# Attention scores over all 128 rows with padded queries, and maxima issued further ahead

**Profiler page.** How to read it: one execution, slowest core, us unless ns; L and a number is a source line. 1 busy time by engine, 2 the same in 40 slices (tenths; PEclk the granted TensorE clock), 3 DMA queues, 4 the chain that set the end, 5 groups by cost and what they waited for, 6 DMA issues and landing times.

```text
span 242.2 us, 3118 instructions; the slowest of 8 cores (235.1 to 242.2 us)
## 1 busy us (share of the span) xinstructions
PE 203.5 (84%) x1160; PEld 125.9 (52%) x1160; DVE 137.4 (57%) x291; ACT 104.3 (43%) x162; POOL 50.4 (21%) x58
## 2 busy tenths in 40 slices
PE   0489799997995798999678959887899799999981
PEld 0487556764431366555323313222247699999951
DVE  0057797647551456987635535661405778778651
ACT  2078513032520344346733335654365576454353
POOL 6000000010216061313099700092140000000000
PEclk9999999999999999999958976997699999999999
DMA  6999999999998596749900000000000000000002
GB/s 130 276 330 336 309 330 337 345 329 257 298 299 311 172 350 224 189 143 132 115 0 1 0 6 0 1 2 0 0 3 0 0 3 0 3 1 1 3 0 87
DMA packets 8456, 32.22 MB, mean 133 GB/s; under 512 B 1296, under 2 KB 2488, under 8 KB 5880
## 3 DMA queue, kind: packets, MB, share of 16 engines
q1 hardware_dynamic: 7688, 31.02, 43.3%
q10 hardware_dynamic: 752, 0.99, 1.5%
HBM read 29.34 MB, written 2.62 MB: 132 GB/s over the span
## 4 chain that ended last, share of the span: by engine, by line
PE 55%; DMA 14%; ACT 11%; DVE 10%; SPq 4%; issue 3%; POOL 1%; POOLq 1%; ACTq 0%; DVEq 0%
PE pair L993 17%; PE pair L1199 7%; DMA up_raw<-in_up_wT 5%; PE pair L1207 5%; PE pair L1221 5%; DMA qpad<-mrow 5%; DMA chunk<-in_gen_w 5%; PE val_ps L993 4%; PE gate_ps L993 4%; SPq L331 3%; PE gen_down_ps L1030 3%; DVE mx L898 2%; ACT pbuf L476 2%; ACT denb L476 2%; PE y_ps L1080 2%
## 5 line engine op out<-in xcount | busy, mean ns | idle before, releaser
L898 DVE TENSOR_REDUCE mx<-pair 128x1 f32<-128x512 f32 x64 | 41.7, 686 | 32.0 <-PE pair L1199 32.0
L476 ACT ACTIVATE pbuf<-pair 128x1024 f32<-128x1024 f32 x32 | 32.6, 1022 | 42.3 <-PE pair L1207 27.9
L1199 PE MATMUL pair<-kring,qpad 128*128 128x512 f32 x64 | 29.7, 509 | 1.8 <-DVE kring L876 0.9
L1199 PEld LDWEIGHTS pair<-kring,qpad 128*128 128x128 f32 x64 | 12.3, 205 | 22.2 <-DVE mx L898 12.1
L1207 PE MATMUL pair<-qpad,kring 49*128 49x512 f32 (+1 forms) x64 | 17.4, 552 | 4.6 <-DMA qpad<-mrow 4.6
L1221 PE MATMUL pair<-pbuf,vaug 128*32 128x512 f32 (+1 forms) x160 | 19.9, 605 | 1.1 <-ACT on L476 1.1
L1009 PE MATMUL pair<-ident_b 128*128 128x512 bf16 x45 | 13.4, 393 | 4.2 <-DMA qpad<-mrow 4.2
L1207 PEld LDWEIGHTS pair<-qpad,kring 49*128 49x128 f32 (+1 forms) x64 | 6.5, 207 | 16.4 <-issue 10.6
L397 POOL TENSOR_TENSOR rows_lo<-xres,rows_hi 128x256 fp32r<-128x256 f32 x3 | 2.4, 807 | 57.0 <-DVE rows_hi L761 57.0
L476 ACT ACTIVATE qT<-qT_ps 128x1024 bf16<-128x1024 bf16 x4 | 4.1, 1024 | 20.3 <-PE qT_ps L1070 20.3
L456 POOL TENSOR_TENSOR diag<-neg_ident,mx 128x512 fp32r<-128x512 f32 x6 | 7.1, 1186 | 25.9 <-DVE mx L898 18.0
(11 more groups left out here) (239 smaller groups left out, 479.6 us busy)
## 6 DMA issues: line engine op xcount, KB each, us to landing
chunk<-in_gen_w SPq DMA_DIRECT2D x16, 1024.0 KB, 15.9
up_raw<-in_up_wT SPq DMA_DIRECT2D x4, 512.0 KB, 11.7
down_raw<-in_down_wT SPq DMA_DIRECT2D x1, 1024.0 KB, 14.2
fgate_raw<-in_gate_wT SPq DMA_DIRECT2D x1, 1024.0 KB, 7.3
fhid_raw<-in_hid_wT SPq DMA_DIRECT2D x1, 1024.0 KB, 9.7
fout_raw<-in_out_wT SPq DMA_DIRECT2D x1, 1024.0 KB, 11.9
k_parts<-k_stage SPq DMA_DIRECT2D x2, 512.0 KB, 2.8
qpad<-q_parts SPq DMA_DIRECT2D x6, 128.0 KB, 4.5
```

The costliest lines, as they stand in the source:

```text
L476: return nc.scalar.activation(out, in_, fn, **kw)
L898: v.tensor_reduce(mx[:, n:n + 1], mx_bank((hd, qt)), AX, ALU.max).then_inc(S["mx"], 1)
L1199: mm(mx_bank((hd, qt)), qpad[:, hd, qt * P:(qt + 1) * P], kring[:, hd // 2, :], start=True, stop=True) \
```

**Old kernel.**

- median of 3 runs: 242.32 us (241.15 to 242.82)
- profiled execution: 243.97 us, span of its slowest core 242.2 us (cores 235.1 to 242.2)
- TensorE busy: 203.5 us (84%)
- VectorE, ScalarE, GpSimd busy: 137.4, 104.3, 50.4 us
- chain that ended last, by engine: PE 55%, DMA 14%, ACT 11%, DVE 10%
- granted TensorE clock: 0.50 in 124 to 128, 144 to 148 and 168 to 172 us; 1.00 in 132 to 140 and 152 to 164 us

**Task.**

```python
def _attention(x, W_q, W_k, W_v, W_o):
    b, l, dm = x.shape
    d_head = dm // N_HEADS
    scale = sqrt(N_HEADS / dm)
    ...
    q = split(x @ W_q.T)
    k = split(x @ W_k.T)
    v = split(x @ W_v.T)
    attn = jax.nn.softmax(scale * jnp.einsum('bnqd,bnkd->bnqk', q, k), axis=-1)
    o = jnp.einsum('bnqk,bnkd->bnqd', attn, v)
    o = o.transpose(0, 2, 1, 3).reshape(b, l, dm)
    return o @ W_o.T
```

**Patch.**

`scores` contracts over all 128 rows of `kring` and of `qpad`, whose rows outside a head's own strip are zero, instead of over the head's strip. The fillers ahead of six of the steps are gone. `PACE` issues more maxima in the first pairs, so that all are issued by the end of pair 5. The turned rows are copied after the first exponential of the pair before (the second for pair 2) instead of the third. VectorE evacuates the second half of the values after head 5 instead of head 3.

```diff
@@ -44,11 +44,10 @@
 NSLOT = 6
 NMX = 3
 
-PACE = (21, 29, 38, 47, 56, 65, 69, 69)
-TURN = {(c - 1, 2): c for c in ROW_PAIRS}
+PACE = (23, 34, 43, 52, 61, 69, 69, 69)
+TURN = {(c - 1, 0 if c > 2 else 1): c for c in ROW_PAIRS}
 WEIGH = {(2, 1): (0, 0), (2, 3): (0, 1), (3, 0): (0, 2), (3, 1): (0, 3), (4, 1): (1, 0), (4, 3): (1, 1),
          (5, 0): (1, 2), (5, 1): (1, 3), (6, 1): (2, 0), (6, 3): (2, 1), (7, 0): (2, 2), (7, 1): (2, 3)}
-FILLED = ((3, 2), (3, 3), (4, 0), (5, 2), (5, 3), (6, 0))
 EVAC = {(4, 0): 0, (6, 0): 1, (7, 2): 2}
 SPREAD = {11: 0, 15: 1}
 RECIPROCAL = {(5, 0): 0, (7, 0): 1}
@@ -898,8 +897,8 @@
                     v.tensor_reduce(mx[:, n:n + 1], mx_bank((hd, qt)), AX, ALU.max).then_inc(S["mx"], 1)
                 if hd in (0, 1):
                     low_qk(hd + 2)
-                if hd in (1, 3):
-                    value_rows(hd // 2)
+                if hd in (1, 5):
+                    value_rows(hd // 4)
                 if hd in SPREAD:
                     spread_sums(SPREAD[hd] + 1, every)
             spread_sums(NG - 1, every)
@@ -1190,9 +1189,6 @@
                     else:
                         pe.wait_ge(S["mx"], KT * kind + which + 1)
 
-            def strip(hd, rows):
-                return slice(STRIP * (hd % 2), STRIP * (hd % 2) + rows)
-
             def max_scores(hd, qt):
 
                 mx_free((hd, qt))
@@ -1203,8 +1199,7 @@
 
                 by_diag = c in DIAG_PAIRS
                 for hd in (2 * c, 2 * c + 1):
-                    rows = strip(hd, MAX_ROW + (not by_diag))
-                    ins = mm(st_ps[kt % 2][:, hd % 2], kring[rows, c, kt * P:(kt + 1) * P], qpad[rows, hd, :],
+                    ins = mm(st_ps[kt % 2][:, hd % 2], kring[:, c, kt * P:(kt + 1) * P], qpad[:, hd, :],
                              start=True, stop=not by_diag)
                 return ins
 
@@ -1298,8 +1293,6 @@
                         pe.wait_ge(mrow_sem[c], 32)
                     if KT * c + kt >= 2:
                         pe.wait_ge(S["exp"], KT * c + kt - 1)
-                    if (c, kt) in FILLED:
-                        keep_busy(2, st_ps[kt % 2][:, 0])
                     ins = scores(c, kt)
                     keep_pace()
                     if c in DIAG_PAIRS:
```

**Effect.** New time over old: 0.937, so faster.

| | before | after |
|---|---|---|
| median | 241.99 us | 227.75 us |
| ratio to before | | 0.937 (95% interval 0.928 to 0.947) |
| profiled execution, span of its slowest core | 242.2 us | 225.9 us (cores 219.0 to 225.9) |
| first score of pair 2 to first score of pair 7, median of 8 cores | 49.7 us | 34.4 us |
| half-clock time in 118 to 178 us, median of 8 cores | 16.8 us | 3.6 us |

The change made the kernel faster: by 14 us from median to median, by 15 us by the ratio. Three runs of after took 224.88, 227.68 and 227.82 us.

What follows compares the result with a forecast made beforehand. The prediction took TensorE to bound the kernel, held up by load waits and clock falls. Waits, clock, fillers and shape summed to 20 to 23 us, less 4 taken back, giving 224 us, between 216 and 233.

Steps and rivals of the forecast that it cites:

- the sum of 18 us: Whole kernel: gains of 20 to 23 us, less 4 us taken back, giving the forecast of 224 us.
- The waits: TensorE's waits at each row pair for its row of maxima, 8.8 us in all: nearly all go.
- The clock: Three falls to half clock after the long waits cost about 10 us; they go with the idle gaps.
- The shape: Scores: full height doubles passes; dropping shape changes of about 0.27 us cancels it or better, 0 to 3 us gained.
- The fillers: Twelve filler products ahead of scores, 4.0 us busy, go, partly from inside the waits: about 2 us gained.
- VectorE's floor: Eight maxima take about 5.5 us on VectorE, so pairs of 9 to 11 us can't fall below about 6.
- The wait on the sums of the heads: Waits on the heads' sums, together with the last pairs' exponentials and diagonals, take back 4 us of the gain.

**Why the prediction was right, and which of its steps failed.**

The prediction was 224 us, in 216 to 233 us; the kernel took 227.75 us. The direction and most of the size held, one cause was put in the wrong place, and the sum of 18 us was some 3 to 4 us too large.

**The main cause.** The time went out of pairs 2 to 6 of the attention, which took 49.7 us before and 34.4 us after (medians of eight cores). Two things above all left them: TensorE's waits for the loads of the rows of maxima, 8.8 us before on the slowest core (7.1 to 8.9 us on the eight) and none after; and the time at half clock, 16.8 us before and 3.6 us after. Issuing the maxima and their turned rows earlier, with strips and fillers kept, brought the kernel to 0.956 of before; scores over all 128 rows, and nothing else, brought it to 0.977; both, with the fillers gone, to 0.937 (each against the kernel before on the same chip).

**The waits: held.** The prediction took nearly all of the 8.8 us to go, since the maxima are turned about two steps earlier. All of it went in every kernel that issues the maxima earlier, and none of it in the kernel that changes only the scores to full rows. In its place came one wait of 2.2 us for VectorE.

**The clock: most of the size, wrong reason.** The prediction took the falls of the clock to end with the waits for the loads. This is the step that failed. With the maxima issued earlier and strips and fillers kept, the loads were waited for no more, yet half-clock time was still 12.0 us: the clock fell at a new wait of 2.2 us for VectorE on six of eight cores, and behind a later one of 1.5 us on five. Full rows alone, with all waits in place, brought it from 16.8 to 10.8 us, and the earlier maxima with strips and no fillers to 9.0 us. It took both to reach 3.6 us. The prediction gave the full rows no part in this, and counted the shape as 0 to 3 us of product time. 13.2 us less at half clock gave back, as an estimate, 5.5 to 6.6 us, the second term after the waits: 6.6 us if half of it counts, 5.5 us at the rate of pair 4 of the kernel after, which took 10.4 us with 3.6 us at half clock and 8.9 us without. On the core from which the prediction read its 10 us, where 20.4 us became 3.6 us, the same working gives 7.0 to 8.4 us. That it came so near was luck in part: the full rows took away what the earlier maxima left. The Trainium skill, in "TensorE: Matmul & The Clock Gate", section "What's actually happening", says that the throttled state is the default and that activity releases it; the traces agree in that the falls in these pairs began in or behind an idle stretch, and the clock never fell in these pairs once the wait of 2.2 us was taken out as well. Not all work released it, though: with strips one core stayed at half clock for some 17 us behind that wait, while its TensorE waited for nothing.

**The shape: held.** The prediction read from the rows that two strip scores share one pass, that a change of shape costs about 0.27 us, and that the two cancel or better. At full clock the change of shape measured 0.20 us each way from start to start; the 0.27 us came from lengths, of which some 0.07 us lie behind the next start. With strips put back into the kernel after, pairs 2, 3 and 5, which have maxima between their scores, were 0.3 to 0.5 us longer (6.8 against 6.3 us in pair 2), and pair 6, which has none, 0.6 us shorter. So full rows gained some 0.7 us in these four pairs; in pair 4 the clock hides it. The rest of the 3.1 us between the two kernels in pairs 2 to 6 (37.5 and 34.4 us) went with the clock, 9.0 against 3.6 us at half clock. The Trainium skill says in "TensorEngine Tiling (Array Packing)", section "Key Properties", that switching the tiling mode drains TensorE and that tiles work independently; the 0.20 us a switch and the shared pass of two strips agree with both.

**The fillers: a little more than predicted.** About 2 us were taken for them. With strips, and without the waits that had covered them, two pairs took 1.3 and 1.5 us more with fillers than without.

**VectorE's floor: the number held, the engine didn't.** The prediction said that pairs can't fall below about 6 us since eight maxima take 5.5 us on VectorE. Pairs 2, 3 and 5 took 6.0 to 6.3 us at full clock (medians), but TensorE set them: on the slowest core it was busy for all of 124 to 136 us, and VectorE for 2.7 to 3.5 us of each 4.

**The wait on the sums of the heads: the mechanism held.** The prediction took back 4 us for it and for the last pairs. VectorE stood 1.62 us before the first spreading of the heads' sums, which ScalarE had not yet evacuated, and TensorE 2.17 us behind it; on five of eight cores the clock then fell. With that spreading moved one head later both the wait and the fall were gone, and pairs 2 to 6 were 2.5 us shorter.

**The sum.** It came to 18 us; the medians differ by 14 us, and the ratio makes 15 us. The sum was made from the rows of one core, the slowest of before: 20.4 us at half clock, as on two others, where three cores had 10.8 us. On that core pairs 2 to 6 did go from 51.1 to 34.4 us, 16.7 us less, and with 0.6 us in pairs 0 and 1 and 1.0 us behind pair 7 that makes 18 us. But it began its attention 1.9 us later in the profile after (first score at 104.4 us, not 102.5 us), which leaves 16.3 us between the two profiled executions, and that of before, 243.97 us, was itself 2 us above its kernel's median. After the change the cores differ by when they start (97.4 to 104.4 us) more than by pairs 2 to 6 (33.0 to 34.7 us).

**What to carry to other kernels.**

A small load that needs results of an engine and that TensorE waits for in every pair cost twice here, once as the wait and once as the clock behind it; issuing its producer a few steps ahead took away the first, but part of the second only. Where products of two heights alternate, packing strips may cost more in changes of shape than it saves: take the start-to-start times of mixed and unmixed groups from the timeline. When work is moved ahead on an in-order queue, look for the one instruction in that queue whose input did not move with it; here moving that one, the spreading of the heads' sums, by one head was worth another 2.5 us.

**What the runs showed of the hardware that was not expected.**

The same wait of 2.2 us cost different amounts of clock. With full-height scores five of eight cores had 3.6 us at half clock behind it and three had none; with strips and no fillers all eight had some, 3.6 to 16.8 us. Two filler products at six steps did not lower the median (12.0 us with them, 9.0 us without), though with them two cores had none. With strips the clock of one core also fell in pair 1, for some 7 us, behind two waits of 0.35 and 0.49 us; with full rows a core that waited 1.8 us at the end of that pair kept the full clock. Why cores of one run differ is not shown by these runs, nor whether it is the height of the products or the gaps at the changes of shape that keeps the clock down.
